# A graph-network kernel on one core: the one-hot matrices of the second layer are stored and loaded again in the last pass

## The chip, the cores and the metric

The kernel runs on 1 core of one Trainium2 chip, as one program with one launch. The metric is device time in microseconds (us), the median of three runs. TensorE is PE in the profile, VectorE is DVE, ScalarE is ACT, GpSimd is POOL and SyncE is SP.

## The reference

Four graph layers run one after the other on 3125 nodes with 256 features and 53125 edges sorted by destination, each with a norm ahead and a residual sum behind. Two layers matter here. The second layer (L1) sums, for every node, the projected rows of its edges' sources:

```python
h = xb @ weight
msg = norm[:, None] * h[src]
out = jax.ops.segment_sum(msg, dst, num_segments=N) + bias
```

The fourth layer (L3) is an attention layer with 4 heads of 64 features:

```python
s = x_l[src] + x_r[dst] + e_feat
s = jax.nn.leaky_relu(s, NEG_SLOPE)
alpha = jnp.einsum('ehc,hc->eh', s, att)
amax = jax.ops.segment_max(alpha, dst, num_segments=n)
ex = jnp.exp(alpha - amax[dst])
denom = jax.ops.segment_sum(ex, dst, num_segments=n)
alpha = ex / (denom[dst] + 1e-16)
out = jax.ops.segment_sum(alpha[..., None] * x_l[src], dst, num_segments=n)
```

## The kernel before

Edges are cut into 440 items of up to 128 edges, so that the destinations of an item all lie in one tile of 128 nodes. The one-hot matrix of an item says which edge belongs to which node of the tile. With edges on the partitions ("onehot", float32) it is the weight of a product that sums edge rows into node rows. With nodes on the partitions ("places", bfloat16) it is the weight of a product that spreads node rows to edges, the x_r[dst] above. Both can be made from five rows of terms (`terms_d`): a product with the constant `a5` gives the squared distance of edge and node, and relu(1 - distance) in the eviction is 1 or 0.

The second layer's edge pass (lines 1183 to 1314) goes over the items one by one. GpSimd gathers the source rows of an item into a ring of eight slots (L1191) and waits for the product of the item eight before. SyncE loads the edge attributes of four items at a time (L1203). VectorE makes the one-hot of item t + 4 (make_onehot, L1269) and then adds the product of item t into `acc` (L1304). TensorE does one float32 product an item (L1259; the trace shows two passes of each). ScalarE splits edge attributes into three parts now and then (L1221) and is idle otherwise.

The last pass (lines 1800 to 2260) is written out by hand in steps of two items; two steps are a quad, ten steps a group of 20 items. Each engine has one loop over the steps, and in each step the functions stand in a fixed order; `quads_at(s, n)` gives quad q in step s = 2q + n. For quad q:

- `far(q)` (PE, L1881), two steps ahead: a product of five rows of terms into bank 5, and `place(q)` (ACT, L2010): its eviction into `place_ring`.
- `sums(s)` (PE, L1905 to L1911): for each of the two items three products with places, one with the edge attributes, and in even steps one with the identity, which adds the gathered rows of x_l. In odd steps VectorE adds these rows in PSUM instead (`fill`, L2107).
- `bend(s)` (ACT, L2022, L2023): the evictions; then `scale_soft` (DVE, L2098) and `reduce_soft` (DVE, L2118) give the logits.
- Once a group, `mask`, `scans`, `states`, `top`, `turn_back`, `weights`, `deposit` and `rescale` find the running maxima and the exponentials. `states` (L2152) waits for TensorE's `spread_ends` (L1950).
- `near(q)` (PE, L1890), in step 2q + 17: four products of terms into bank 5, and `make_onehots(q)` (ACT, L2016): their eviction into `onehot`.
- `weigh(q)` (DVE, L2209) scales the gathered rows of three heads, `beside(q)` (ACT, L2068) those of the fourth, in step 2q + 18.
- `collect(t)` (PE, L1973): the product of the weighted rows with the one-hot, into bank 6 or 7, and `add(t)` (DVE, L2223): the sum into `acc`. Two items of a quad are collected in step 2q + 19 and two in step 2q + 20, and each is added one step later. In an odd step VectorE's order is add, fill, add, reduce.

The nodes' own edges (`own_turn`, `own_copy`, `own_sums`, `own_bend`, `own_scale`, `own_dot`) run in eight of the first twenty steps and after the last sums; own_turn (L1922) writes bank 5 in the first steps and waits there for the eviction of places. GpSimd gathers rows into 44 slots (L1811) and waits for the sums 22 items back and for weigh and beside 44 items back. SyncE loads edge attributes (L1824), terms (L1831, L1836) and masks (L1842).

Of the kernel before, what the change touches and what calls it, by code (L numbers as in the profile page):

```python
# [21 lines left out]
P = 128  # L22
NODES = 3125
EDGES = 53125
FEAT = 256
# [24 lines left out]
DVE_HEADS = 3  # L50
# [25 lines left out]
def build(nc, io, out):  # L76
# [51 lines left out]
    with ctx:  # L128
# [64 lines left out]
        terms_d = dram("terms_d", [TERMS, ITEMS * P], BF16)  # L193
        node_terms_d = dram("node_terms_d", [TERMS * P], BF16)
# [981 lines left out]
        FOLD_AT = 40  # L1176

# [7 lines left out]
        with nc.Block() as block:  # L1185
# [9 lines left out]
            def _(sp):  # L1195
                for dst, name in ((wbuf[:, :, 0:FEAT], "l2_w"), (wt2, "l2_wt"), (attn2[:], "l2_attn")):
                    sp.dma_start(dst, io[name]).then_inc(l2_loads, 16)
                sp.dma_start(row_b[:], io["l1_bias"].broadcast_to([P, FEAT])).then_inc(l2_loads, 16)
                for c in range(EDGE_CHUNKS):
                    slot = c % 2  # L1200
                    if c >= 2:
# [3 lines left out]
                                 ).then_inc(attrs_landed[slot], 16)  # L1205

            @block.scalar
            def _(act):
# [20 lines left out]
                for k in range(SPLITS):  # L1229
                    for n in range(3):  # L1230
                        part(k, n)
                    if k + 2 < SPLITS:
                        load_attrs(k + 2)
# [4 lines left out]
            def _(pe):  # L1238
# [9 lines left out]

                for t in range(ITEMS):
# [453 lines left out]
        terms = xs[0:TERMS, 5216:6240].bitcast(BF16).rearrange("p (w s e) -> p w s e", w=2, s=2)  # L1703
# [17 lines left out]
        front_in = [sem(f"front_in{u}") for u in range(2)]  # L1721
        back_in = [sem(f"back_in{u}") for u in range(2)]
        masks_in = [sem(f"masks_in{u}") for u in range(2)]
        far3 = sem("far3")
        placed3 = sem("placed3")
# [21 lines left out]
        near3 = sem("near3")  # L1747
        onehots3 = sem("onehots3")
# [13 lines left out]
        pair_rows = attr_parts_d.rearrange("b p c -> (b p c)").rearrange("(k g e) -> k g e", g=EDGE_TILES, e=P)  # L1762

# [34 lines left out]
        with nc.Block() as block:  # L1798
            @block.gpsimd
            def _(pool):  # L1800
                for t in range(ITEMS):
                    if t >= SLOTS // 2:
                        s = (t - SLOTS // 2) // 2
                        if s % 2 == 0:
                            pool.wait_ge(summed3, s + 1)
                        else:
                            pool.wait_ge(filled3, s // 2 + 1)
# [8 lines left out]
            def _(sp):  # L1816
# [11 lines left out]
                def load_front(q):  # L1828
                    if q >= 2:
                        sp.wait_ge(far3, q - 1)  # L1830
                    sp.dma_start(terms[:, 0, q % 2, :], terms_d[:, q * 4 * P:(q + 1) * 4 * P]).then_inc(front_in[q % 2], 16)  # L1831

                def load_back(q):
                    if q >= 2:
                        sp.wait_ge(near3, q - 1)
                    sp.dma_start(terms[:, 1, q % 2, :], terms_d[:, q * 4 * P:(q + 1) * 4 * P]).then_inc(back_in[q % 2], 16)  # L1836
# [7 lines left out]
                load_front(0)  # L1844
                load_attrs(0)
                load_attrs(1)
                load_front(1)
                for t in range(2, 8):
                    load_attrs(t)
                for k in range(2):  # L1850
                    load_masks(k)
                    load_back(k)
                load_front(2)
                for s in range(LAST_STEP + 1):
# [3 lines left out]
                    for q in quads_at(s, -6):  # L1858
                        if q >= 3:
                            load_front(q)  # L1860
                    for q in quads_at(s, 13):
                        if q >= 2:
                            load_back(q)
# [5 lines left out]
            def _(pe):  # L1869
                tiles = {}  # L1870

                def far(q):

                    pe.wait_ge(front_in[q % 2], 16 * (q // 2 + 1))
                    if q >= 1:
                        pe.wait_ge(placed3, q)
# [577 lines left out]
```

## Time and profile before

| | us |
|---|---|
| median of three runs | 2045.13 |
| lowest and highest | 2044.76, 2048.58 |
| the profiled execution | 2049.13 |
| its span in the trace | 2047.3 |

| engine | busy us | share of the span | instructions |
|---|---|---|---|
| PE (products) | 1464.2 | 72% | 8359 |
| DVE | 1483.5 | 72% | 3686 |
| ACT | 709.4 | 35% | 2010 |
| POOL | 1075.9 | 53% | 1237 |

Shares of busy time are averages over stages with different limits, so the profile has to be read stage by stage. In a row of a group, "busy" is the time in which at least one of its instructions ran, and the mean is that of one. Products are pipelined: a second may start while the first one's end is still shown, so the time that a stream of products takes is read from start to start. "Idle before" names what ended the engine's wait.

### The profile page before, as it was taken

What the parts mean: (1) busy time and instruction counts of PE and PEld (TensorE: products, weight loads), DVE (VectorE), ACT (ScalarE), POOL (GpSimd) and SP (SyncE); (2) the same over time, 40 slices, a digit from 0 to 9 for tenths busy, and PEclk for the clock granted to TensorE, in tenths of its full rate; (3) what the DMA queues carried; (4) which work ended last, traced back from release to release, by engine and by line L of the source; (5) the groups of instructions that cost most, each with busy time, mean ns of one, the idle gap of its engine ahead of it and who ended that gap; (6) DMA issues with size and microseconds to landing.
All of it is one profiled execution on the core that took longest, in us unless ns stands there. A gap on an engine that the chain in (4) does not pass through costs nothing. (4 is left out here: it accounts for less than half of the span.)

```text
span 2047.3 us, 36501 instructions
## 1 busy us (share of the span) xinstructions
PE 1464.2 (72%) x8359; PEld 914.0 (45%) x8359; DVE 1483.5 (72%) x3686; ACT 709.4 (35%) x2010; POOL 1075.9 (53%) x1237
## 2 busy tenths in 40 slices
PE   1755557666777767776556789888989898998840
PEld 0654445333333333333434455555555555555520
DVE  4787877665555555556466568888888888888789
ACT  0422246500000000002446445555555555555433
POOL 3255300277777777773270446666566666566233
PEclk9555555877777777677767899999999999999975
DMA  5567500355555555553431333343344443344121
GB/s 112 174 189 190 152 5 20 111 143 140 155 137 137 146 154 137 138 138 82 94 99 56 107 80 103 102 107 100 104 103 106 103 105 104 103 104 105 37 75 55
DMA packets 267262, 225.74 MB, mean 110 GB/s; under 512 B 166167, under 2 KB 232786, under 8 KB 266217
## 3 DMA queue, kind: packets, MB, share of 16 engines
q0 software_dynamic: 45328, 123.85, 22.1%
q1 hardware_dynamic: 205961, 82.96, 16.3%
q10 hardware_dynamic: 15808, 17.04, 2.5%
q8 instruction: 66, 1.08, 0.2%
q14 instruction: 99, 0.81, 0.1%
HBM read 188.15 MB, written 35.49 MB: 109 GB/s over the span
## 5 line engine op out<-in xcount | busy, mean ns | idle before, releaser
L1811 POOL DMA_INDIRECT arena<-l_table,src_idx x440 | 462.6, 1051 | 377.5 <-issue 121.3
L1191 POOL DMA_INDIRECT arena<-gcn_table,src_idx x440 | 418.8, 952 | 292.7 <-POOLq L1062 154.6
L1259 PE MATMUL banks<-arena,onehot 128*128 128x272 f32 x880 | 390.9, 566 | 171.5 <-issue 58.4
L1304 DVE TENSOR_TENSOR acc<-acc,banks 128x272 f32 x440 | 192.5, 438 | 237.5 <-PE banks L1259 233.7
L1259 PEld LDWEIGHTS banks<-arena,onehot 128*128 128x128 f32 x880 | 189.2, 254 | 372.7 <-DVE onehot L1269 173.1
L1973 PE MATMUL banks<-x,onehot 128*128 128x264 f32 x880 | 287.8, 425 | 58.0 <-DVE acc L2223 57.1
L2022 ACT ACTIVATE x<-banks 128x512 f32<-128x512 f32 (+1 forms) x233 | 138.9, 596 | 378.5 <-PE banks L1911 212.7
L1905 PE MATMUL banks<-xr_parts,place_ring 128*128 x1320 | 219.0, 278 | 20.0 <-issue 18.9
L1973 PEld LDWEIGHTS banks<-x,onehot 128*128 128x128 f32 x880 | 137.4, 189 | 158.5 <-issue 143.9
L2223 DVE TENSOR_TENSOR acc<-acc,banks 128x264 f32 x440 | 184.1, 418 | 27.0 <-PE banks L1973 22.9
L1221 ACT CAST xr_parts<-xr_parts 128x512 bf16<-128x512 f32 x26 | 16.1, 618 | 494.4 <-DVE xr_parts L1274 494.4
L1905 PEld LDWEIGHTS banks<-xr_parts,place_ring 128*128 128x128 bf16 x1320 | 125.9, 99 | 80.3 <-issue 30.9
L2098 DVE TENSOR_TENSOR x<-x,tile_col 128x1040 f32<-128x1040 f32 (+2 forms) x123 | 144.1, 1172 | 8.7 <-ACT x L2023 8.7
L1269 DVE TENSOR_SCALAR onehot<-iota_b,place_cols 128x128 f32<-128x128 bf16 x440 | 135.8, 309 | 13.7 <-ACT acc L1226 4.2
L1911 PE MATMUL banks<-arena,ident 128*128 128x260 f32 x440 | 136.3, 392 | 0.0
L831 PE MATMUL banks<-node_parts,place_ring 128*128 128x50 bf16 x1320 | 86.0, 215 | 69.3 <-DVE place_ring L859 66.8
L2118 DVE TENSOR_REDUCE wbuf<-x 128x16 f32<-128x1040 f32 x110 | 134.8, 1226 | 0.0
L2107 DVE TENSOR_TENSOR banks<-banks,arena 128x520 f32<-128x520 f32 x110 | 77.1, 701 | 65.9 <-PE banks L1908 65.9
L1908 PE MATMUL banks<-we_parts,place_ring 128*128 128x260 bf16 x440 | 121.4, 276 | 0.0
L2068 ACT ACTIVATE x<-arena,wbuf 128x64 f32<-128x64 f32 x440 | 116.9, 351 | 1.3 <-issue 1.3
L831 PEld LDWEIGHTS banks<-node_parts,place_ring 128*128 128x128 bf16 x1320 | 71.1, 114 | 80.7 <-issue 52.5
L2209 DVE TENSOR_TENSOR x<-arena,wbuf 128x768 f32<-128x768 f32 x110 | 103.3, 939 | 0.0
(376 smaller groups left out, 2443.5 us busy)
## 6 DMA issues: line engine op xcount, KB each, us to landing
acc<-src_rows_d SPq DMA_DIRECT2D x110, 128.0 KB, 3.7
acc<-dst_rows_d SPq DMA_DIRECT2D x110, 128.0 KB, 4.2
place_ring<-attr_parts_d SPq DMA_DIRECT2D x440, 32.0 KB, 2.0
attr_parts_d<-xr_parts ACTq DMA_DIRECT2D x26, 384.0 KB, 3.5
arena<-gcn_table,src_idx POOLq DMA_INDIRECT x440, 2.8
arena<-l_table,src_idx POOLq DMA_INDIRECT x440, 2.9
arena<-edge_attr_d SPq DMA_DIRECT2D x110, 32.0 KB
x<-terms_d SPq DMA_DIRECT2D x220, 5.0 KB
```

Of the source, the lines that this page charges most:

```text
L831: pe.matmul(bank[slot][:, u * VALS:(u + 1) * VALS], place_ring[:, slot, 0, e], node_parts[:, part, :], start=(part == 0), stop=(part == 2))
L1191: pool.indirect_dma_start(g_ring[:, t % RING, 0:FEAT], None, gcn_table, bass.IndirectOffsetOnAxis(ap=src_idx[:, t:t + 1], axis=0)).then_in ...
L1259: pe.matmul(bank[u % ACC_BANKS][:, 0:GCN_COLS], onehot[:, u, :], g_ring[:, u, :], start=True, stop=True).then_inc(summed1, 1)
L1269: dve.tensor_scalar(onehot[:, t % RING, :], iota_b[:], dst_col[:, t:t + 1], None, ALU.is_equal).then_inc(onehot1, 1)
L1304: dve.tensor_tensor(into, into, bank[t % ACC_BANKS][:, 0:GCN_COLS], ALU.add).then_inc(added1, 1)
L1811: pool.indirect_dma_start(slots[:, t % SLOTS, :], None, l3_table, bass.IndirectOffsetOnAxis(ap=src_idx[:, t:t + 1], axis=0)).then_inc(rows ...
L1905: pe.matmul(into, places, xr_parts[:, bass.ds(tiles[t // G][t % G], 1), k, :].rearrange("p a f -> p (a f)"), start=(k == 0), stop=False)
L1911: ins = pe.matmul(into, ident[:], slots[:, t % SLOTS, :], start=False, stop=True)
L1973: pe.matmul(bank[6 + t % 2][:, 0:OUT_COLS], onehot[:, t % 8, :], weighted[:, t % 8, :], start=True, stop=True).then_inc(collected3, 1)
L2022: act.activation(into[:, :, :, 0:HEAD_DIM], sums[:, :, 0:FEAT].rearrange("p i (h d) -> p i h d", h=HEADS), ACT.Relu)
L2098: return dve.tensor_tensor(rows, rows, att_cols.unsqueeze(1).broadcast_to([P, n, L3_COLS]), ALU.mult)
L2223: dve.tensor_tensor(into, into, bank[6 + t % 2][:, 0:OUT_COLS], ALU.add).then_inc(added3, 1)
```

## The change

In the second layer's pass, SyncE stores each four one-hots that VectorE made (256 KB, `onehots_d`). There also, TensorE now does the far product (one for four items, in the middle of them), ScalarE evicts it into `place_ring` as places, and SyncE stores that (128 KB, `places_d`). make_onehot waits for the store of the one-hots that lay in its slot. In the last pass, SyncE loads places and one-hots in place of the terms; far, place, near and make_onehots are gone there. Bank 5 is free from the first steps on, so collect goes round three banks (5, 6, 7) and waits for the addition three items back, not two. The identity product adds the gathered rows in three of four steps, and `fill` remains where s % 4 is 3. VectorE weighs two heads and ScalarE two.

```diff
-DVE_HEADS = 3
+DVE_HEADS = 2
...
+                    if c >= 2:
+                        sp.wait_ge(far1, c - 1)
+                    sp.dma_start(far_terms[:, slot, :], terms_d[:, c * CHUNK_EDGES:(c + 1) * CHUNK_EDGES]).then_inc(far_in[slot], 16)
+                    sp.wait_ge(onehot1, (c + 1) * CHUNK)
+                    sp.dma_start(onehots_d[c, :, :], onehot[:, slot * CHUNK:(slot + 1) * CHUNK, :].rearrange("p u n -> p (u n)")
+                                 ).then_inc(onehots_out[slot], 16)
+                    if c >= 1:
+                        store_places(c - 1)
...
+                def place(c):
+
+                    act.wait_ge(far1, c + 1)
+                    if c >= 2:
+                        act.wait_ge(places_out[c % 2], 16 * (c // 2))
+                    act.activation(place_ring[:, c % 2, 0, :], bank[4 + c % 2][:, :], ACT.Relu, bias=ones[:, 0:1], scale=-1.0).then_inc(placed1, 1)
...
+                    if t % CHUNK == 2:
+                        far(t // CHUNK)
...
                     if t >= RING:
                         dve.wait_ge(summed1, t - RING + 1)
+                        dve.wait_ge(onehots_out[t // CHUNK % 2], 16 * (t // RING))
...
+        def filled_by_dve(s):
+            return s % 4 == 3
...
+                def load_places(q):
                     if q >= 2:
+                        sp.wait_ge(summed3, 2 * q - 2)
+                    sp.dma_start(place_ring[:, q % 2, 0, :], places_d[q, :, :]).then_inc(places3_in[q % 2], 16)
+
+                def load_onehots(q):
+                    if q >= 4:
+                        sp.wait_ge(collected3, 4 * q - 12)
+                    sp.dma_start(onehots_of(q).rearrange("p u n -> p (u n)"), onehots_d[q, :, :]).then_inc(onehots3_in[q % 4], 16)
...
+                    for q in quads_at(s, -3):
+                        if q >= 2:
+                            load_places(q)
+                    if 2 <= s < 6:
+                        load_onehots(s - 2)
                     for q in quads_at(s, 13):
-                        if q >= 2:
-                            load_back(q)
+                        if q >= 4:
+                            load_onehots(q)
...
-                    pe.wait_ge(placed3, q + 1)
+                    pe.wait_ge(places3_in[q % 2], 16 * (q // 2 + 1))
...
-                        ins = pe.matmul(into, attrs_turned[:, t // 4 % 2, t % 4, :], we_parts[:], start=False, stop=s % 2 == 1)
-                        if s % 2 == 0:
+                        ins = pe.matmul(into, attrs_turned[:, t // 4 % 2, t % 4, :], we_parts[:], start=False, stop=filled_by_dve(s))
+                        if not filled_by_dve(s):
...
-                    if t >= 2:
-                        pe.wait_ge(added3, t - 1)
-                    pe.matmul(bank[6 + t % 2][:, 0:OUT_COLS], onehot[:, t % 8, :], weighted[:, t % 8, :], start=True, stop=True
+                    if t >= 3:
+                        pe.wait_ge(added3, t - 2)
+                    elif t == 0:
+                        pe.wait_ge(own_bent, OWN_FIRST)
+                    pe.matmul(bank[5 + t % 3][:, 0:OUT_COLS], onehots_of(q)[:, t % 4, :], weighted[:, t % 8, :], start=True, stop=True
                               ).then_inc(collected3, 1)
...
-                    if s % 2 == 1 and s < PAIR_STEPS:
+                    if filled_by_dve(s) and s < PAIR_STEPS:
                         fill(s)
```

VectorE in the last pass, from a weigh (L2209) over the next odd step to the next scale_soft (L2098), before (`x` holds the weighted rows and the bent sums, `wbuf` the shares and the logits, `arena` the gathered rows; an ISA row sets the address of the addition behind it):

```order
L2209 TENSOR_TENSOR x<-arena,wbuf 128x4x192
L2223 ISA
L2223 TENSOR_TENSOR acc<-acc,banks 128x264
L2107 TENSOR_TENSOR banks<-banks,arena 128x2x260
L2223 ISA
L2223 TENSOR_TENSOR acc<-acc,banks 128x264
L2118 TENSOR_REDUCE wbuf<-x 128x4x4
L2223 ISA
L2223 TENSOR_TENSOR acc<-acc,banks 128x264
L2098 TENSOR_TENSOR x<-x,tile_col 128x1040
```

The same stretch of the changed kernel, in a quad whose odd step has s % 4 = 1:

```order
L2216 TENSOR_TENSOR x<-arena,wbuf 128x4x128
L2230 ISA
L2230 TENSOR_TENSOR acc<-acc,banks 128x264
L2230 ISA
L2230 TENSOR_TENSOR acc<-acc,banks 128x264
L2125 TENSOR_REDUCE wbuf<-x 128x4x4
L2230 ISA
L2230 TENSOR_TENSOR acc<-acc,banks 128x264
L2105 TENSOR_TENSOR x<-x,tile_col 128x1040
```

The fill between the two additions is gone, and the weigh has 128 columns an item in place of 192.

TensorE in the last pass, the end of an odd step and the start of the next, before:

```order
L1905 MATMUL banks<-xr_parts,place_ring 128x260
L1908 MATMUL banks<-we_parts,place_ring 128x260
L1890 MATMUL banks<-a,x 128x128 x4
L1973 MATMUL banks<-x,onehot 128x264 x2
L1180 TENSOR_LOAD item_tile
```

The same place in the changed kernel, for an odd step with s % 4 = 1:

```order
L1935 MATMUL banks<-xr_parts,place_ring 128x260
L1938 MATMUL banks<-we_parts,place_ring 128x260
L1941 MATMUL banks<-arena,ident 128x260
L2004 MATMUL banks<-x 128x264 x2
L1188 TENSOR_LOAD item_tile
```

The four near products are gone, and the identity product (L1941) stands in the odd step; in even steps the far product (L1881) that stood ahead of the two collects is gone. (The last row of each fence loads the tiles of the next group's items.)

SyncE in the second layer's pass, before:

```order
L1197 DMA wbuf<-in_l_w 128x2x256
L1197 DMA xr_parts<-in_l_wt 128x512
L1197 DMA attn<-in_l_attn 128x4
L1198 DMA row_b<-in_l_bias 128x256
L1203 DMA arena<-edge_attr_d 128x4x16 x110
```

One chunk of four items of the changed kernel, from the store of the chunk before it:

```order
L1223 DMA onehots_d<-onehot 128x512
L1216 DMA arena<-edge_attr_d 128x4x16
L1221 DMA xr_parts<-terms_d 5x512
L1223 DMA onehots_d<-onehot 128x512
L1210 DMA places_d<-place_ring 128x512
```

The load of attributes now stands behind a store of one-hots, and a chunk has four transfers in place of one.

## Rows read from the trace of the kernel before

**Rows 1.** Stretches: us; PE, PEld, DVE, ACT, POOL busy; clock, DMA share, GB/s.

```profile
391.00:951.00 560.00, 391.84 (x888) 190.90 (x888) 313.05 (x916) 29.01 (x40) 418.78 (x440) 0.74 0.52 142
1152.00:1228.00 76.00, 66.71 (x390) 43.33 (x391) 44.56 (x59) 29.19 (x82) 41.81 (x41) 0.94 0.39 100
1300.00:1800.00 500.00, 449.20 (x2580) 281.26 (x2579) 433.76 (x837) 262.82 (x828) 305.11 (x291) 0.99 0.40 104
```

**Rows 2.** The second layer's gathers by line; below, its products (busy, mean ns | idle).

```profile
L1191 POOL DMA_INDIRECT arena<-gcn_table,src_idx x440: 942/946/1302, 391.2 to 947.1; - x147
...
  issue: 69.2, 227
...
DMA to landing us min/median/max: 2.6/2.8/5.9
...
L1259 PE MATMUL banks<-arena,onehot 128*128 128x272 f32 x880 | 390.9, 566 | 171.5 <-issue 58.4 <-DVE onehot L1269 51.9 <-DVE acc L1304 24.2
```

**Rows 3.** Timeline of PE: the first products of two even steps, one group apart.

```profile
1500.37 0.50 PE L1905 MATMUL banks<-xr_parts,place_ring 128*128 x3
...
1534.66 0.50 PE L1905 MATMUL banks<-xr_parts,place_ring 128*128 x3
```

**Rows 4.** Who waited for whom, 1300 to 1850 us: us, times, longest.

```profile
PE banks L1973 <- DVE acc L2223: 41.3, 127, 0.5
DVE banks L2107 <- PE banks L1908: 36.1, 48, 0.8
...
DVE from_left L2152 <- PE banks L1950: 16.9, 16, 1.1
```

**Rows 5.** Timeline of PE in one even step and the next odd step's start.

```profile
1507.97 0.60 PE L1911 MATMUL banks<-arena,ident 128*128 128x260 f32 x2
1508.41 0.50 PE L1905 MATMUL banks<-xr_parts,place_ring 128*128 x3
...
1508.86 0.60 PE L1911 MATMUL banks<-arena,ident 128*128 128x260 f32 x2
...
1509.70 1.16 PE L1973 MATMUL banks<-x,onehot 128*128 128x264 f32 x4
1510.70 0.50 PE L1905 MATMUL banks<-xr_parts,place_ring 128*128 x3
```

**Rows 6.** Groups of the last pass: busy us, mean ns of one | idle before.

```profile
L1811 POOL DMA_INDIRECT arena<-l_table,src_idx x440 | 462.6, 1051 | 377.5 <-issue 121.3 <-DVE x L2209 77.7 <-POOLq L1440 77.6
...
L2098 DVE TENSOR_TENSOR x<-x,tile_col 128x1040 f32<-128x1040 f32 (+2 forms) x123 | 144.1, 1172 | 8.7 <-ACT x L2023 8.7
...
L1911 PE MATMUL banks<-arena,ident 128*128 128x260 f32 x440 | 136.3, 392 | 0.0
...
L2068 ACT ACTIVATE x<-arena,wbuf 128x64 f32<-128x64 f32 x440 | 116.9, 351 | 1.3 <-issue 1.3
L2209 DVE TENSOR_TENSOR x<-arena,wbuf 128x768 f32<-128x768 f32 x110 | 103.3, 939 | 0.0
...
L2016 ACT ACTIVATE onehot<-banks,ones 128x512 f32<-128x512 f32 x110 | 77.2, 702 | 3.7 <-PE banks L1890 3.7
L2107 DVE TENSOR_TENSOR banks<-banks,arena 128x520 f32<-128x520 f32 x110 | 77.1, 701 | 65.9 <-PE banks L1908 65.9
...
L1890 PE MATMUL banks<-a,x 5*128 5x128 bf16 x440 | 43.3, 217 | 0.4 <-ACT place_ring L2010 0.4
L1881 PE MATMUL banks<-x,a 5*128 5x512 bf16 x110 | 43.2, 392 | 8.2 <-DMA x<-terms_d 8.2
```

**Rows 7.** Who waited for whom, 1150 to 1230 us.

```profile
PEld banks L1922 <- ACT place_ring L2010: 9.8, 8, 1.3
```

**Rows 8.** DMA: a queue (packets, MB, share of 16 engines); two issues (KB, us to landing).

```profile
q10 hardware_dynamic: 15808, 17.04, 2.5%
...
acc<-dst_rows_d SPq DMA_DIRECT2D x110, 128.0 KB, 4.2
...
attr_parts_d<-xr_parts ACTq DMA_DIRECT2D x26, 384.0 KB, 3.5
```

More of the change, by code:

```diff
@@ L1176, in build @@
         FOLD_AT = 40
+        far_terms = spare[0:TERMS, 5632:5632 + 4 * P].bitcast(BF16).rearrange("p (s e) -> p s e", s=2)
+        far_in = [sem(f"far_in{u}") for u in range(2)]
+        far1 = sem("far1")
+        placed1 = sem("placed1")
+        onehots_out = [sem(f"onehots_out{u}") for u in range(2)]
+        places_out = [sem(f"places_out{u}") for u in range(2)]
         def item_tiles(eng, t0, n, table=None, top=NODE_TILES - 1):
@@ L1205, in _ @@
                                  ).then_inc(attrs_landed[slot], 16)
+                    if c >= 2:
[6 more added lines that the diff above has]
+                        store_places(c - 1)
+                store_places(EDGE_CHUNKS - 1)
+                for u in range(2):
+                    sp.wait_ge(onehots_out[u], 16 * EDGE_CHUNKS // 2)
+                    sp.wait_ge(places_out[u], 16 * EDGE_CHUNKS // 2)
             @block.scalar
@@ L1226, in _ @@
                 act.copy(acc[:, :, 0:FEAT], h[:]).then_inc(own_rows_in, 1)
+                def place(c):
[3 more added lines that the diff above has]
+                    act.activation(place_ring[:, c % 2, 0, :], bank[4 + c % 2][:, :], ACT.Relu, bias=ones[:, 0:1], scale=-1.0).then_inc(placed1, 1)
                 load_attrs(0)
                 load_attrs(1)
[L1229 to L1233, printed above, removed]
+                for c in range(EDGE_CHUNKS):
+                    for k in range(SPLITS):
+                        for n, at in enumerate((0, 16, 26)):
+                            if (k * SPLIT_STEP + at) // CHUNK == c:
+                                part(k, n)
+                                if n == 2 and k + 2 < SPLITS:
+                                    load_attrs(k + 2)
+                    place(c)
                 for u in range(2):
@@ L1247, in fold, with far @@
                     ins.then_inc(folded, 1)
+                def far(c):
+                    pe.wait_ge(far_in[c % 2], 16 * (c // 2 + 1))
+                    if c >= 2:
+                        pe.wait_ge(placed1, c - 1)
+                    pe.matmul(bank[4 + c % 2][:, :], a5[:], far_terms[:, c % 2, :], start=True, stop=True).then_inc(far1, 1)
                 for t in range(ITEMS):
@@ L1870, in _ @@
                 tiles = {}
[L1872 to L1876, printed above, removed]
-                    if 2 <= q <= OWN_FIRST + 1:
-                        pe.wait_ge(own_copied, q - 1)
-                    if q >= 10:
-                        pe.wait_ge(onehots3, q - 9)
-                    pe.matmul(bank[5][:, :], a5[:], terms[:, 0, q % 2, :], start=True, stop=True).then_inc(far3, 1)
-                def near(q):
-                    pe.wait_ge(back_in[q % 2], 16 * (q // 2 + 1))
-                    if q >= 1:
-                        pe.wait_ge(onehots3, q)
-                    pe.wait_ge(placed3, min(q + 10, QUADS))
-                    for j in range(4):
-                        ins = pe.matmul(bank[5][:, j * P:(j + 1) * P], terms[:, 1, q % 2, j * P:(j + 1) * P], a5[:], start=True, stop=True)
-                    ins.then_inc(near3, 1)
                 def sums(s):
@@ L1983, in _ @@
                         own_sums(o)
-                    for q in quads_at(s, -2):
-                        if q >= 1:
-                            far(q)
-                    for q in quads_at(s, 17):
-                        near(q)
                     for q in quads_at(s, 19):
@@ L2222, in add @@
                         dve.wait_ge(acc_zero, 1)
[L2223 removed]
+                    dve.tensor_tensor(into, into, bank[5 + t % 3][:, 0:OUT_COLS], ALU.add).then_inc(added3, 1)
                 for s in range(LAST_STEP + 1):
```

84 lines of the change are left out of this document (29 added, 55 removed).

## Prediction

> **What bounds the kernel now.** I read the stretches of the two passes that the change touches first, then who waits for whom in each, then the timeline of one group of twenty items. The span is 2047.3 us and the profiled execution took 2049.13 us, 4.0 us over the median of 2045.13; the sum below is made against 2049.1, and 4.0 is taken off at the end.
>
> The second layer's edge pass is the 560 us from 391 to 951 [rows 1]. GpSimd issues 440 gathers there, median 0.946 us, and sits idle 69.2 us 227 times before them, 0.305 us each [rows 2]: 1.25 us a gather. First to last gather is 391.2 to 947.1, 555.9 us, and 439 x 1.25 is 549. So GpSimd's pace is the pass: TensorE is busy 392 us of it, VectorE 313, ScalarE 29, the DMA engines 0.52.
>
> The last pass starts about 1152. In its steady middle TensorE is busy 449 of 500 us and VectorE 434 [rows 1]. Ten steps make one group; the same row returns after 1534.66 - 1500.37 = 34.29 us [rows 3]. VectorE is busy 433.8 / 500 x 34.29 = 29.75 us of that. In 550 us (16.04 groups) it waited 36.1 us for the sums that it fills and 16.9 us for the ends of the scans [rows 4], 2.25 and 1.05 us a group; the other 1.24 us are small pieces. TensorE in turn waited 41.3 us for VectorE's additions into `acc`, 2.6 us a group [rows 4]: collect(4q+1) needs bank 7 or 6 empty, and the addition that empties it stands behind fill(s) on VectorE. So the two hold each other up, and neither is full.
>
> **Steady part of the last pass, VectorE.** 110 fills become 55: 2.5 a group at 0.701 us [rows 6], 1.75 us. The weighing falls from 768 to 512 columns. No row has 512; the fill's 520 take 0.701 us and 768 take 0.939 [rows 6], 0.96 ns a column, so 0.69 us. The bounds are 0.63 (in proportion, 0.939 x 512 / 768) and 0.70 (the 520-column row), and I take the fit, as 520 is close: 5 x 0.246 = 1.2 us a group. Neighbours overlap by some 0.08 us, so I count 2.85 off: 26.9 us busy. The wait for the ends (1.05) and the 1.24 stay. The waits for sums were 2.25: with half the fills at most half should be left, and TensorE, no longer held by the additions, comes earlier; between 0 and 2.25 I take 0.5. Together 29.7 us a group, 4.6 us less. The ends: 2.9 us less if that wait stays whole, 6.3 if it and the 1.24 vanish.
>
> **The same, TensorE.** It loses far and near, 43.2 + 43.3 us [rows 6] or 3.9 us a group. It gains 110 identity products: one with its second pass takes 0.44 us from start to start (1507.97 to 1508.41 [rows 5]), 0.62 by busy time (136.3 us over 220 [rows 6]): 2.2 to 3.1 us a group. From starts, an item costs 0.89 with the identity and 0.45 without, two collects 1.00 [rows 5]. A quad then has four items, three identities and four collects: 5.1 us, 25.5 a group, below 29.7. From above, its busy time now, 449.2 / 500 x 34.29 = 30.8, less 3.9 plus 3.1 gives 30.0, and that counts the tails of products with nothing behind them. The third bank takes the additions off its path: collect(t) now waits for t-3's addition, which is ahead of the fill. So TensorE stays just under VectorE, and is late next if VectorE gains more than I count.
>
> **The same, others.** GpSimd needs 20 x 1.25 = 25.0 us a group, and gathers here take 1.051 us in the mean against 0.946 [rows 2, 6], 2.1 us a group more: 27.1, covered by 29.7 with little to spare. ScalarE loses 110 evictions for one-hots and as many alike for places, 77.2 us each, and gets twice the 116.9 us of weighing [rows 6]; it is busy 263 of 500 us [rows 1], so nothing. SyncE issues two loads a quad as before, but 128 KB and 256 KB in place of two of 5 KB. The one-hots are asked for six steps (17 us) before their use. The places are asked for when sums(2q-3) is done and used by sums(2q); between lie three pairs of collects, one even and one odd step, 3 x 1.0 + 1.8 + 0.9 = 5.7 us at the least [rows 5]. The slowest landing of a load of 128 KB is 4.2 us [rows 8]; behind SyncE's other issues it just fits.
>
> With 200 steps (20 groups) of this kind: -92 us.
>
> **Start and end of the last pass.** In the first 19 steps own_turn waited 9.8 us for evictions of places in bank 5 [rows 7], and ten far products of 0.39 go; ten identity products come (4.4 us): -9.3, of which I take -8, between -4 (half of the waits comes back as others) and -14 (the identities fall into waits). The first sums now need a 128 KB load in place of a 5 KB load, a product and an eviction: 0. In the tail ten near groups and lighter weighings go: -4, between 0 and -8.
>
> **The second layer's pass.** TensorE gets 110 products of 0.39 us (43 us) beside 168 us of slack, ScalarE 110 evictions of 0.70 us (77 us) beside 530. VectorE's make_onehot now waits for a store; the store is issued once item 4c+3's one-hot is made and needed five items (6.25 us) later, and the longest store on record, 384 KB, lands in 3.5 us [rows 8]. The loads of edge attributes stand behind these stores on SyncE, but wait for a product that comes later than the one-hot the store waits for. The DMA engines: ScalarE's queue moved 17.04 MB in 2.5% of 16 x 2047 us [rows 8], 48 us a MB; a chunk's 393 KB is 18.9 us over 16 engines, 1.2 us in every 5, so 0.52 becomes 0.76. A gather lands after 2.8 us, at the longest 5.9 [rows 2]; with eight slots, 0.95 us of issue, 0.3 of gap and 1.13 for its two products of 0.566 [rows 2], the ring holds until 8 x 1.25 - 2.4 = 7.6 us. So GpSimd keeps its 1.25: 0, up to +10. The last stores land after the last product: +3.
>
> **Sum.** -92 - 8 - 4 + 3 = -101: 1948 on the profiled execution, **1944 us** on the median. Ends: -58 - 4 + 10 = -52 (1993) and -126 - 14 - 8 = -148 (1897).
>
> **Rivals.**
> *The stores starve the gathers (slower).* From a landing of 7.6 us the ring of eight is empty when TensorE wants it, and the pass runs at (landing + 2.4) / 8 an item. It eats the whole gain at 1.25 + 104 / 440 = 1.49 us an item, a landing of 9.5 us; at 11 us the pass is 186 us longer and the kernel takes about 2127. For it: the longest landing, 5.9 us, is twice the median while ScalarE's stores are bursts too. Against: 0.76 is no full engine. In the Trainium skill, "DMA: Bandwidth & Descriptors", Issuing engines are not separate DMA queues, transfers of all queues run on the same 16 engines and interleave, which is this rival's mechanism; the 2.8 to 5.9 us agree in direction, and no row here shows 0.76 with gathers.
> *The places come late.* If their load lands 1 us beyond its 5.7 us window, TensorE waits once a quad, 100 us in 100 quads, and the gain is gone: about 2040. The 4.2 us row is a broadcast, and the window is met by it; the added traffic speaks for it.
> *GpSimd becomes the bound.* Gathers beside VectorE's operations on two SBUF operands stretch (1.051 against 0.946). If each weighing (0.69 us) and each scaling (1.17 [rows 6]) stalled a gather for its whole length, GpSimd would need 25.0 + 5 x 1.86 = 34.3 us a group, no less than now: 2045 - 8 - 4 + 3 = 2036. Against: by the same count today it would need 25.0 + 5 x 2.11 = 35.6, more than the 34.29 measured, and it is busy 305 of 500 us. That full block is what the Trainium skill's "SBUF — State Buffer", Who interferes with whom, states for operations with two SBUF inputs against GpSimd's reads; by that rule the pass gains nothing, and the rows bear out a part of it only.
>
> **Chances.** Forecast (1897 to 1993) 0.72. Starved gathers 0.10, of which 0.07 end slower. Late places 0.08 (half under 2041). GpSimd 0.06. The rest, 0.04, is spread. The range is 1900 to 2010: it holds the forecast's cases and the milder half of the others. A measurement of this kernel tells 0.2%, 4 us, from no change. Faster 0.85, within 0.2% 0.05, slower 0.10.
>
> **What would show it.** In the changed profile the period of a group falls from 34.3 to about 29.7 us; VectorE's wait for the sums falls from 36 to about 8 us in 550 us, TensorE's wait for the additions to near 0; gathers of the second layer's pass still follow each other at 1.25 us, with landings under 7 us, and the DMA share there is near 0.76; own_turn's wait is gone. I am wrong if the group stays over 31.5 us, if the second layer's pass grows by over 10 us, or if TensorE waits for places.

## The result: 65 us faster, a third less than forecast

The changed kernel takes 1981.35 us (median of 4 runs, 1979.87 to 1983.63) against 2046.86 for the kernel before (the three runs above and a fourth): a ratio of 0.967, with a 95% interval from 0.966 to 0.969. It is faster, and inside the range, but 37 us over the 1944 that I forecast. The profiled executions took 1983.63 and 2049.13 us, 65.5 us apart where the sum said 101.

Laid side by side, the two traces differ by stage as follows (first gather, last gather, and the first product of a step of the last pass):

| stretch | before, us | after, us | difference | forecast |
|---|---|---|---|---|
| start to the second layer's first gather | 391.2 | 391.8 | +0.6 | 0 |
| first to last of its gathers | 555.9 | 558.0 | +2.1 | 0 |
| last gather to the last pass's sums 0 | 205.6 | 208.3 | +2.7 | +3 |
| sums 0 to sums 20 | 77.0 | 68.5 | -8.5 | -8 |
| sums 20 to sums 219 | 686.8 | 629.4 | -57.4 | -92 |
| sums 219 to the last addition, and the rest | 130.8 | 125.1 | -5.7 | -4 |

One line misses, the steady part of the last pass: at -57.4 it lies just outside the -58 to -126 that I had given it. Every other line came within 3 us. The two stretches of the changed kernel, beside [rows 1] (us; PE, PEld, DVE, ACT, POOL busy; clock, DMA share, GB/s):

```profile
391.00:951.00 560.00, 405.59 (x993) 204.06 (x993) 310.59 (x916) 102.27 (x149) 421.25 (x440) 0.76 0.75 219
1300.00:1800.00 500.00, 434.69 (x2568) 322.60 (x2569) 431.27 (x880) 266.70 (x1054) 352.39 (x316) 0.99 0.63 174
```

In the second layer's pass the DMA share is 0.75, as forecast, and the gathers keep their pace; their landings, 2.8 us at the median before [rows 2], are now:

```profile
L1199 POOL DMA_INDIRECT arena<-gcn_table,src_idx x440: 942/946/1452, 391.8 to 949.8; - x147
...
DMA to landing us min/median/max: 2.7/3.4/6.2
```

In the last pass TensorE and VectorE are no fuller than they were, at 435 and 431 of 500 us. The group of ten steps is read from PE's timeline, at the first products of steps 40 and 200, 16 groups apart:

```profile
1289.90 0.41 PE L1935 MATMUL banks<-xr_parts,place_ring 128*128 x2 [0.83 <-issue]
...
1797.28 0.53 PE L1935 MATMUL banks<-xr_parts,place_ring 128*128 x3 [0.77 <-issue]
```

That is 507.38 / 16 = 31.71 us; the same two steps before stand at 1299.88 and 1852.28, 34.53 us. VectorE's work in a group is 431.27 / 500 x 31.71 = 27.4 us, close to the 26.9 I had counted. So its work did go down, and the group did not follow. Who waited for whom from 1300 to 1850 us, beside [rows 4] (us, times, longest):

```profile
ACT x L2034 <- PE banks L1941: 228.4, 97, 5.3
...
PE banks L2004 <- ACT x L2083: 33.8, 56, 1.2
PE banks L2004 <- DVE acc L2230: 23.7, 20, 1.3
...
DVE banks L2114 <- PE banks L1938: 21.4, 26, 0.9
DVE acc L2230 <- PE banks L2004: 20.3, 20, 1.6
...
DVE from_left L2159 <- PE banks L1978: 10.8, 9, 1.3
```

TensorE's longest wait is a new one: its collects (L2004) wait for ScalarE's copy of the shares (L2083), the end of `beside`. And ScalarE's bends (L2034) in turn wait for TensorE's sums (L1941). Two stretches of the timeline show what stands ahead of that copy. Here rows of ACT, PE and DVE in one even step and the odd step behind it:

```profile
1546.35 0.60 ACT L2034 ACTIVATE x<-banks 128x512 f32<-128x512 f32 x1 [3.73 <-PE banks L1941]
...
1546.89 2.02 ACT L2081 ACTIVATE x<-arena,wbuf 128x64 f32<-128x64 f32 x8
...
1548.81 0.21 ACT L2083 COPY x<-wbuf 128x32 f32<-128x32 f32 x1
1549.01 0.60 ACT L2034 ACTIVATE x<-banks 128x512 f32<-128x512 f32 x1
...
1549.36 1.13 PE L2004 MATMUL banks<-x 128*128 128x264 f32 x4 [0.38 <-ACT x L2083]
...
1550.18 0.43 DVE L2230 TENSOR_TENSOR acc<-acc,banks 128x264 f32 x1 [0.79 <-PE banks L2004]
1550.32 0.50 PE L1935 MATMUL banks<-xr_parts,place_ring 128*128 x3
...
1552.29 0.60 ACT L2034 ACTIVATE x<-banks 128x512 f32<-128x512 f32 x1 [2.62 <-PE banks L1941]
...
1554.75 0.21 ACT L2083 COPY x<-wbuf 128x32 f32<-128x32 f32 x1
...
1555.20 1.13 PE L2004 MATMUL banks<-x,onehot 128*128 128x264 f32 x4 [1.06 <-DVE acc L2230]
```

Follow it round. The even step's bend starts at 1546.35. Eight weighings stand behind it, and the copy ends at 1549.02, 2.67 us after the bend began. The odd step's collect begins 0.34 later. The next even step's sums follow the collect at 1550.32 (0.96), and when they are done the next bend starts, at 1552.29 (1.97). That is a **ring of two engines**: 2.67 + 0.34 + 0.96 + 1.97 = 5.94 us a quad here. In the mean of quads 30 to 94 the four links are 2.67, 0.26, 1.38 and 2.05, together 6.36; the third is longer than here, as TensorE's once-a-group products stand in it. Links that go round must add up to the period; what makes these its cause is that they hold hardly any slack. The first is 2.66 or 2.67 in every quad, the second 0.25 at the least, and in the third and fourth TensorE is idle 0.16 us a quad in the mean. Before the change the second was 0.69 in the mean and that idle time 0.45. VectorE's addition at 1550.18 waits in the ring's wake; it does not make it.

The last row needs care: there the wait is put down to an addition, but the copy ended at 1554.96, 0.24 us before. In quads 30 to 94 the first collect starts 0.25 us after ScalarE's copy at the least, and 0.25 at the median; in 63 of the 65 it starts within 0.35. So ScalarE opens nearly every quad, also where the waits name VectorE. Before the change that distance was 0.45 us at the median, and within 0.35 in 24 of 65. ScalarE's rows of an even step of that kernel, in the step of [rows 5]:

```profile
1509.49 0.60 ACT L2022 ACTIVATE x<-banks 128x512 f32<-128x512 f32 x1 [2.87 <-PE banks L1911]
...
1510.03 0.70 ACT L2010 ACTIVATE place_ring<-banks,ones 128x512 bf16<-128x512 f32 x1
1510.61 1.06 ACT L2068 ACTIVATE x<-arena,wbuf 128x64 f32<-128x64 f32 x4
1511.57 0.21 ACT L2070 COPY x<-wbuf 128x32 f32<-128x32 f32 x1
```

From the bend's start to the copy's end these are 2.29 us, against 2.67 now: the eviction of the places (0.58 from its start to the next one) left this stretch, and four more weighings (0.96) came into it.

### The profile page after: what moved, and what is told of

It reads as the page before. It is cut to its first block and busy times, and to the rows that moved or that the text cites. A ratio compares the mean times of both kernels' runs of the same rounds, so it can differ in the third digit from the quotient of the medians.

```text
span 1981.1 us, 36827 instructions
## 1 busy us (share of the span) xinstructions
PE 1408.6 (71%) x8139; PEld 954.0 (48%) x8139; DVE 1420.9 (72%) x3631; ACT 758.1 (38%) x2340; POOL 1109.8 (56%) x1237
## 5 line engine op out<-in xcount | busy, mean ns | idle before, releaser
L1862 POOL DMA_INDIRECT arena<-l_table,src_idx x440 | 490.5, 1115 | 286.9 <-issue 121.3
L1304 PE MATMUL banks<-arena,onehot 128*128 128x272 f32 x880 | 367.1, 547 | 159.1 <-DVE onehot L1315 63.0
L1304 PEld LDWEIGHTS banks<-arena,onehot 128*128 128x128 f32 x880 | 193.4, 251 | 304.5 <-DVE onehot L1315 110.1
L2034 ACT ACTIVATE x<-banks 128x512 f32<-128x512 f32 (+1 forms) x233 | 138.9, 596 | 330.7 <-PE banks L1941 288.9
L1258 ACT ACTIVATE place_ring<-banks,ones 128x512 bf16<-128x512 f32 x110 | 75.6, 687 | 429.6 <-PE banks L1290 426.3
L2081 ACT ACTIVATE x<-arena,wbuf 128x64 f32<-128x64 f32 x880 | 222.2, 342 | 3.0 <-PE banks L2004 1.5
L1941 PE MATMUL banks<-arena,ident 128*128 128x260 f32 x660 | 202.4, 389 | 0.0
L2105 DVE TENSOR_TENSOR x<-x,tile_col 128x1040 f32<-128x1040 f32 (+2 forms) x123 | 144.7, 1176 | 21.5 <-ACT x L2035 21.5
L2004 PE MATMUL banks<-x,onehot 128*128 128x264 f32 x448 | 125.8, 405 | 38.3 <-ACT x L2083 20.4
L2004 PE MATMUL banks<-x 128*128 128x264 f32 x432 | 118.2, 397 | 34.7 <-ACT x L2083 19.2
L2004 PEld LDWEIGHTS banks<-x,onehot 128*128 128x128 f32 x448 | 82.0, 195 | 69.0 <-issue 58.1
L2004 PEld LDWEIGHTS banks<-x 128*128 128x128 f32 x432 | 77.3, 190 | 62.4 <-issue 52.5
```

The source lines that it names most:

```text
L1304: pe.matmul(bank[u % ACC_BANKS][:, 0:GCN_COLS], onehot[:, u, :], g_ring[:, u, :], start=True, stop=True).then_inc(summed1, 1)
L1862: pool.indirect_dma_start(slots[:, t % SLOTS, :], None, l3_table, bass.IndirectOffsetOnAxis(ap=src_idx[:, t:t + 1], axis=0)).then_inc(rows ...
L1941: ins = pe.matmul(into, ident[:], slots[:, t % SLOTS, :], start=False, stop=True)
L2004: pe.matmul(bank[5 + t % 3][:, 0:OUT_COLS], onehots_of(q)[:, t % 4, :], weighted[:, t % 8, :], start=True, stop=True).then_inc(collected3, 1)
L2034: act.activation(into[:, :, :, 0:HEAD_DIM], sums[:, :, 0:FEAT].rearrange("p i (h d) -> p i h d", h=HEADS), ACT.Relu)
L2081: act.activation(weighted[:, t % 8, d], slots[:, t % SLOTS, d], ACT.Identity, scale=shares3[:, g % 2, 4 * k + j, hd:hd + 1])
```

## The theories

- **T1**, from the rows above: the weighing moved to ScalarE ends too late for the collects, and the ring sums, bend, weighing, copy, collect sets the group. My sum had this work at nothing.
- **T2**: GpSimd's gathers set it, 20 x (1.115 + 0.305) = 28.4 us a group with the stretched mean of 1.115 us. That is less than 31.71, and from 1300 to 1850 us the changed kernel has no row in which TensorE or VectorE waits for a gathered row.
- **T3**: VectorE still sets it, by its fills and additions and their coupling with TensorE.

The kernel before was run again beside each set of experiments and had medians of 2050.06 (first four experiments), 2052.32 (next four) and 2054.52 us (last three), so kernels of different sets are compared by their ratios. There is no e6. "Group" is the distance from step 40 to step 200 over 16, as above; "copy" counts the quads of 65 in which the collect starts within 0.35 us of ScalarE's copy.

| kernel | us | ratio to before (95%) | group, us | copy |
|---|---|---|---|---|
| before | 2046.86 | | 34.53 | 24 |
| after | 1981.35 | 0.9671 (0.9657 to 0.9685) | 31.71 | 63 |
| e1 three heads | 1946.02 | 0.9497 (0.9473 to 0.9522) | 29.86 | 19 |
| e2 early weighing | 1917.70 | 0.9363 (0.9336 to 0.9389) | 28.50 | 7 |
| e3 no fills | 1975.28 | 0.9649 (0.9623 to 0.9675) | 31.44 | 62 |
| e4 two banks | 1994.79 | 0.9732 (0.9705 to 0.9760) | 32.17 | 58 |
| e5 early, no fills | 1923.18 | 0.9359 (0.9339 to 0.9380) | 28.41 | |
| e7 fills in odd steps | 1983.49 | 0.9661 (0.9638 to 0.9683) | 31.99 | 64 |
| e8 early, fills in odd steps | 1935.49 | 0.9439 (0.9403 to 0.9476) | 29.26 | |
| e9 loads alone | 2033.34 | 0.9905 (0.9887 to 0.9923) | 34.11 | 25 |
| e10 stores doubled | 2057.53 | 1.0016 (0.9995 to 1.0037) | | |
| e11 doubled, two queues | 2010.32 | 0.9803 (0.9764 to 0.9843) | | |
| e12 early, every eighth fill | 1920.45 | 0.9361 (0.9323 to 0.9398) | 28.48 | |

## Experiments

**e1, three heads on VectorE.** One part of the change undone.

```diff
-DVE_HEADS = 2
+DVE_HEADS = 3
```

> VectorE weighs three heads again, as in the kernel before; the rest of the change stays. T1 (the late weighing of ScalarE holds the collects back): TensorE's wait of the collects for ScalarE's copy, 29.8 us in 1300 to 1800 after the change, falls under 8, VectorE's busy row grows by 1.25 us in each group, and the time falls by 13 to 25 us against the changed kernel (1956 to 1968). T2 (GpSimd's gathers set the pace): within 5 us of the changed kernel. T3 (VectorE's own work, its fills and adds set the pace): 1.25 us x 22 groups, 20 to 30 us longer (2001 to 2011).

35 us less than the changed kernel, though VectorE works more. T1 had the sign, but 35 lies beyond its 13 to 25; T3 expected the opposite sign. In this kernel the head moved from VectorE to ScalarE cost time.

**e2, the weighing one step earlier.** The eight activations move; the copy, now in `shares_beside` with the wait for `deposited3`, and the amount of work stay.

```diff
-                    act.wait_ge(deposited3, g + 1)
...
                     for g in groups_at(s, 17):
                         weights(g)
+                    for q in quads_at(s, 17):
+                        beside(q)
                     for q in quads_at(s, 18):
-                        beside(q)
+                        shares_beside(q)
```

> ScalarE's eight weighings of a quad are issued one step earlier, behind the bend of the odd step; only the copy of the shares stays where it was. Nothing else changes, VectorE's work least of all. T1: the collects' wait for ScalarE falls from 29.8 us to under 8, the group of ten steps goes from 31.5 us towards 29.7, and the time falls by 20 to 38 us (1943 to 1961). T2: GpSimd waits for the same copy less, but its own 28.4 us of a group bound the gain: at most 10 us. T3: the wait changes its name and the time stays within 6 us.

1917.70, 64 us less and again beyond T1's interval (20 to 38). T1's prices went by the waits that name ScalarE, 29.8 us in 500; the copy opens nearly every quad, as above. Now it ends 1.56 us ahead of the collect at the median, and TensorE's waits for it are gone. First the group's two ends in PE's timeline, then the weighings of the whole span by line (busy us, mean ns of one), then the waits from 1300 to 1750 us:

```profile
1279.37 0.53 PE L1935 MATMUL banks<-xr_parts,place_ring 128*128 x3 [0.84 <-ACT x L2035]
...
1735.43 0.41 PE L1935 MATMUL banks<-xr_parts,place_ring 128*128 x2 [0.79 <-ACT x L2035]
```

```profile
L2080 ACT ACTIVATE x<-arena,wbuf 128x64 f32<-128x64 f32 x880 | 222.2, 341 | 2.3 <-PE banks L2004 1.5
```

```profile
PE banks L2004 <- issue: 15.7, 24, 1.0
...
DVE acc L2235 <- DVE acc L2235: 8.4, 38, 0.6
...
PE banks L2004 <- DVE acc L2235: 4.7, 8, 0.9
...
DVE banks L2119 <- PE banks L1938: 3.1, 10, 0.4
```

The same 880 weighings take the same 222.2 us as after the change. **Not how much ScalarE does, but where the weighings stand in its order** cost these 64 us. T2 falls too: it gave at most 10 us. At 28.50 us the gathers' mean is back at 1.052 us, with the gaps 20 x (1.052 + 0.305) = 27.1 us a group, and TensorE waits 0.2 us in 400 for a gathered row.

**e3, no fill by VectorE.**

```diff
-            return s % 4 == 3
+            return False
```

> No fill by VectorE is left: TensorE adds the gathered rows by the identity product in every odd step, not in every second one. VectorE loses 2.5 fills and their waits for TensorE (1.24 us) in a group of ten steps, TensorE gains 5 products of about 0.57 us. T1: the late weighing remains, TensorE gets more in front of it; the time changes by -10 to +15 us. T3: the group falls by 2 to 3 us, the time by 40 to 60 us. T2: within 6 us.

0.9649 against 0.9671, and the intervals overlap: some 5 us, inside T1's -10 to +15 (and T2's 6), where T3 wanted 40 to 60. VectorE's busy time from 1300 to 1800 falls to 413 us, and the group is 31.44.

**e4, two banks for the collects.**

```diff
-                    if t >= 3:
-                        pe.wait_ge(added3, t - 2)
+                    if t >= 2:
+                        pe.wait_ge(added3, t - 1)
...
-                    pe.matmul(bank[5 + t % 3][:, 0:OUT_COLS], onehots_of(q)[:, t % 4, :], weighted[:, t % 8, :], start=True, stop=True
+                    pe.matmul(bank[6 + t % 2][:, 0:OUT_COLS], onehots_of(q)[:, t % 4, :], weighted[:, t % 8, :], start=True, stop=True
```

> The collects get two banks again instead of three, so that each waits for the add two places before it. It prices the third bank, which the change gained by giving up the place and one-hot products' bank. T1: the collects are late by ScalarE, and less room behind them costs more: 10 to 40 us longer, the wait of TensorE for the adds (22.5 us in 1300 to 1800) grows. T3: the adds already follow the collects one by one, 0 to 8 us longer. T2: within 6 us.

13 us longer (1994.79), in T1's interval: the third bank is worth about 0.6%, here behind ScalarE's lateness.

**e5, e8, e12: early weighing with other shares of fills** (none; all odd steps; every eighth step, where the changed kernel has every fourth). **e7: the changed kernel with fills in all odd steps.** Each is the one line of e3 with another condition, with `fills_to` to match.

> The changed kernel with VectorE's fills back in all odd steps, as before the change; loads, two-head weighing and three banks stay. It prices the term of the fills: my sum gave them 1.75 us of VectorE's work and 1.75 us of its waits in a group, 3.5 x 22 = 77 us. If that term held: 55 to 80 us longer (2036 to 2061). T1 (ScalarE's late copy sets the group, VectorE has 4 us of it spare): 0 to 35 us longer, as the fills first use up the time in which VectorE waits.

> Early weighing, and VectorE's fills back in all odd steps. On the changed kernel these fills cost nothing that can be told (1983 against 1981). If ScalarE's late copy was what covered them: with the copy in time VectorE's own work shows, 2.5 fills of 0.70 us more in a group, 28.5 to about 30.2, and the time is 30 to 45 us over the early version's 1918 (1948 to 1963); with the waits for TensorE that I had counted as well, up to 77 us (1995). If the fills cost nothing for another reason (TensorE loses as much as VectorE gains): within 8 us of 1918.

e7 measured 0.9661 against the changed kernel's 0.9671. Behind ScalarE's ring, fills cost nothing that can be told, and taking half of them away gained nothing either. With the ring gone (e8 against e2) they cost 0.0076, 16 us, less than the 30 to 45 expected. From 1300 to 1700 us VectorE is busy 386 of 400 there, 28.2 us of a group of 29.26, against 27.0 of 28.50 in e2: its work grew by 1.2 us a group, not 1.75, and its gaps shrank from 1.5 to 1.0.

> Early weighing as in the second experiment, and no fill by VectorE as in the third. It asks what sets the early version's group of 28.5 us: VectorE, busy 26.9 of it, or TensorE, busy 93% of the window. VectorE: it loses 2.5 fills of 0.70 us in a group, the group falls to about 26.8 and the time by 30 to 40 us against the early version's 1918 (1878 to 1888). TensorE: it gains 5 identity products of 0.38 us in a group, 1.9 us, and the time grows by 0 to 40 us (1918 to 1958).

> Early weighing, and VectorE fills in every eighth step only, between the early version (every fourth; VectorE busy 95%, TensorE 93%) and the one without fills (TensorE busy 100%). If the two engines' work alone sets the group: both come to 26.0 and 27.6 us, the group falls from 28.5 to about 27.7 and the time by 10 to 20 us (1898 to 1908). If what is left is the hand-over between them in each step: within 6 us of 1918.

Both are level with e2 (0.9359 and 0.9361 against 0.9363), and the groups are 28.41, 28.48 and 28.50. The stretch from 1300 to 1700 us, of e2, then of e5, then of e12 (columns as above):

```profile
1300.00:1700.00 400.00, 374.99 (x2283) 283.82 (x2284) 378.97 (x780) 237.71 (x938) 293.20 (x281) 1.00 0.69 193
```

```profile
1300.00:1700.00 400.00, 398.38 (x2437) 311.53 (x2436) 362.50 (x748) 242.01 (x947) 294.00 (x283) 1.00 0.70 193
```

```profile
1300.00:1700.00 400.00, 387.91 (x2359) 296.79 (x2358) 370.24 (x761) 239.87 (x944) 294.29 (x281) 1.00 0.69 193
```

Without fills TensorE is full by its busy time (398 of 400), which counts the tails of its products. With a quarter VectorE has 379 and TensorE 375, with an eighth 370 and 388: neither is full, and still the group is the same. For e2 and e12 the time came out as the expectation of hand-overs had it. That hand-overs are the cause is not shown by it. The traces name one candidate: a quad's first collect starts within 0.35 us of the end of VectorE's weighing (L2221) in 34 of 65 quads of e2, in 16 of e12 and in 13 of e5. No run moved that weighing, so what sets these groups stays open.

**e9, the loads alone.** Three heads, fills in every odd step and two banks, as before the change; only the one-hots and places come from DRAM (the edits of e1, e4 and e7 together).

> The loads alone: one-hots and places come from DRAM, but VectorE weighs three heads, fills in every odd step and the collects have two banks, all as before the change. TensorE loses the place and one-hot products (45 us of 400), ScalarE their two evictions. If these products and their waits held the group up: it falls from 34.3 towards VectorE's busy 29.75 plus 1.5, and the time by 40 to 65 us against the kernel before (1980 to 2005). If VectorE's work and its coupling with TensorE through fills and adds set it: by 0 to 25 us (2020 to 2045), and the gain of the change came from the work moved off VectorE.

0.9905, some 19 us less. So taking the products and evictions out is by itself worth under a third of the changed kernel's gain, and the group is still 34.11. The waits from 1300 to 1700 us point at the additions and fills, as [rows 4] do:

```profile
PE banks L2004 <- DVE acc L2230: 62.2, 106, 1.2
...
DVE banks L2114 <- PE banks L1938: 22.7, 35, 0.8
```

Against this run e1 has two differences only, the third bank and fills in every fourth step for every second. It takes 0.0408 less in ratio, 84 us, its group is 29.86, and the collects hardly wait for additions any more (e1, 1300 to 1750 us):

```profile
PE banks L2004 <- DVE acc L2230: 1.7, 8, 0.3
```

So the change adds up from three steps: the loads -19 us (e9), bank and fills together -84 (e9 to e1), the second head on ScalarE +36 (e1 to the changed kernel). With three heads on VectorE, bank and fills were not priced apart.

**e10, every store twice; e11, the second copies from ScalarE's queue.** The second copies are read by nothing; the waits for the stores count both.

```diff
+                    sp.dma_start(places_e[c, :, :], place_ring[:, c % 2, 0, :]).then_inc(places_out[c % 2], 16)
...
+                    sp.dma_start(onehots_e[c, :, :], onehot[:, slot * CHUNK:(slot + 1) * CHUNK, :].rearrange("p u n -> p (u n)")
+                                 ).then_inc(onehots_out[slot], 16)
```

> The changed kernel with each block of one-hots and places stored twice, the second copies to DRAM that nothing reads: 110 x 384 KB more beside the second layer's gathers, as much as the change added. If the stores run beside the gathers for nothing (the forecast): within 8 us of the changed kernel, the pass from its first to its last gather within 5 us of its 558. If they take the gathers' rate (the rival of starved gathers): 42 MB at the pass's 219 GB/s, up to 190 us longer, and at a quarter of that price 40 us or more.

With the first set of stores the pass grew by 2 us; the second costs the kernel 0.0345 in ratio, 71 us. The pass from its first to its last gather goes from 558.0 to 623.5 us. What it waits for is not what the rival had in mind: not gathered rows, but the small loads of edge attributes. First the pass as one stretch, then who waited for whom in it:

```profile
391.00:1025.00 634.00, 417.46 (x998) 235.37 (x998) 306.26 (x918) 103.02 (x150) 420.83 (x440) 0.71 0.84 262
```

```profile
PE banks L1309 <- DMA arena<-edge_attr_d: 216.6, 62, 16.2
POOL arena L1201 <- PE banks L1309: 122.3, 172, 4.4
```

SyncE issues each of these loads behind the stores of the block before. After the change TensorE already waits 37.5 us for them in this pass (17.2 before), which the gathers' pace covers.

In e11 these two lines stand in ScalarE's loop instead, as `act.dma_start`, behind `place(c)` and waits for the same one-hots and places.

> The doubled stores of the tenth experiment, with the second copies issued from ScalarE, so that they go by its queue and not by SyncE's, on which the edge_attr loads wait their turn behind the stores. The bytes and TensorE's work are the same. If the 74 us are the order of one queue: TensorE's wait for edge_attr (217 us in the pass) falls to that of the changed kernel (37.5) and the time to within 15 us of it (1975 to 1996). If they are the rate that all transfers share: the pass stays at over 620 us and the time over 2040.

Between the two, so neither expectation held: of the 71 us, 44 come back (1.0016 to 0.9803), and the pass is 580.6 us at a DMA share of 0.90. But TensorE's wait for the attributes hardly fell (216.6 to 193.4 us, where one queue's order alone would have given 37.5), and VectorE now waits for ScalarE's stores:

```profile
391.00:975.00 584.00, 389.82 (x986) 220.56 (x987) 303.11 (x909) 104.02 (x150) 420.10 (x440) 0.75 0.90 282
```

```profile
PE banks L1311 <- DMA arena<-edge_attr_d: 193.4, 62, 16.4
...
DVE onehot L1322 <- DMA onehots_e<-onehot: 144.9, 77, 6.2
```

So of the 66 us in the pass 43 came from SyncE having all the stores, and 23 stay with the stores on two engines. Whether the 43 us are the loads' place behind the stores, SyncE's time to issue two stores more a block (0.43 and 0.45 us in its timeline) or the other moment at which ScalarE issues them, these two runs do not separate. In the Trainium skill, "DMA: Bandwidth & Descriptors", Issuing engines are not separate DMA queues, says that starting transfers from several engines saves only the issuing time, usually small. Here the same stores took less time (262 to 282 GB/s), and the saving was 0.39 us a block, about what one of those issues takes.

## Why the prediction was right, and where it was not

- **The step that failed: ScalarE.** I wrote that it "loses 110 evictions for one-hots and as many alike for places", gets twice the weighing, is busy 263 of 500 us, "so nothing". That is a busy share, and the path needed a delay: from the bend of the even step to the end of the copy. That stretch grew from 2.29 to 2.67 us, where the copy already ended only 0.45 us ahead of the collect at the median, 0.25 of it the hand-over itself. e1 takes the second head off it: -35 us. e2 puts the weighings one step earlier: -64 us. Both confirm it, e2 without changing any engine's work. The total stayed in the range because the range was wide and the other terms came as counted, not because the steady term held.
- **VectorE's work held, its worth did not.** 27.4 us a group against 26.9. The waits for sums went from 2.25 to 21.4 / 17.3 = 1.2 us (550 us are 17.3 groups of 31.71), not to 0.5: the sums were late with the ring. With the ring gone they are 3.1 us in 450, 0.2 a group, and the wait for the ends, which I had kept at 1.05, has no row over 3 us. So the 29.7 us a group that I forecast would have been passed, at 28.5, had the weighing been in time.
- **The fills were over-priced.** I counted 3.5 us a group for them, 77 us in the pass. With the third bank in place they are worth nothing in the changed kernel (e7) and 16 us without the ring (e8 against e2). That the two engines held each other up was right all the same: with three heads on VectorE, bank and fills together are worth 84 us (e9 against e1), more than the fills' 77.
- **TensorE just under VectorE, late next.** In the changed kernel that could not be seen. In e2 it is so by busy time, 375 against 379 of 400 us, and in e5 TensorE's is 398.
- **Ramp, tail, stores, the second layer's pass** came to -8.5, -5.7, +2.7 and +2.1 us against -8, -4, +3 and 0. For the pass I had counted 227 gaps before gathers, 69.2 us; 212 more, 68.9 us, are put down to TensorE's product. At 0.325 us each they are hardly longer than the others' 0.305, so the 1.25 us a gather stands. The 3.5 and 4.2 us of [rows 8], which I took for the longest landings, are medians; VectorE waited for a store of one-hots 0.3 us, once.
- **The rivals.** *Starved gathers*: landings at 6.2 us at most, and the pass keeps its pace. But e10 shows that the room was one more set of stores at most, and that what fails first is a load on the same queue, which I had set aside as coming late enough. *Late places*: TensorE waited for them once, 9.9 us at the pass's start; the first sums came 4.85 us after the first gather in both kernels. *GpSimd the bound*: not at 31.71 us, nor at 28.50, where it needs 27.1. The rule of the Trainium skill, "SBUF — State Buffer", Who interferes with whom, that I weighed there, did not decide the time: with a full block my sum had 34.3 us a group, measured were 31.71 and 28.50; the gathers stretched in part, as below.
- I had named a group over 31.5 us as the sign of being wrong. It was 31.71, and the reason is ScalarE. The two waits that I had named as signs did not fall as far either: VectorE's for the sums to 21.4 us in 550, not 8, and TensorE's for the additions to 23.7, not near 0.

## What to carry to other kernels

Work that goes to an engine with idle time is not free if something waits for its end: measure how long before its use the result was ready (here 0.2 us beyond the hand-over), not how busy the engine is, and look for an earlier place in its order. When a trace shows several engines waiting for each other and none full, walk once round from a row back to the same row; if the links hold no idle time, the cheapest link to move is the one that has no input left to wait for. What a term is worth depends on what stands beside it: here half of the fills was worth nothing behind the ring, 16 us without it, and bank and fills together 84 us with three heads. Price it again after each step.

The early weighing, the changed kernel with one block of instructions moved, takes 1917.70 us: 0.936 of the kernel before and 3.2% less than the changed one.

## What the runs showed that I had not expected

The last pass's gathers got longer in the kernel whose collects were late. By line, over the whole span, after the change and then with the early weighing (busy us, mean ns of one, idle before):

```profile
L1862 POOL DMA_INDIRECT arena<-l_table,src_idx x440 | 490.5, 1115 | 286.9 <-issue 121.3 <-POOLq L1486 78.6 <-ACT x L2083 58.3
```

```profile
L1862 POOL DMA_INDIRECT arena<-l_table,src_idx x440 | 462.8, 1052 | 251.8 <-issue 98.5 <-POOLq L1486 78.3 <-DVE x L2221 35.2
```

Before the change it was 1051 ns [rows 6], and the shortest ones take 940 ns in all of them. VectorE runs the same operations after the change as with the early weighing, so the 63 ns are not the amount of its work. The trace shows what the long gathers meet. Of those from 1300 to 1700 us after the change, 252 in all, 69 took over 1.1 us. The scaling (L2105) ran beside 56 of these and the weighing (L2216) beside 52, in the mean of the 69 for 0.66 and 0.31 us of a gather; in the mean of the 162 gathers of at most 0.96 us it is 0.07 and 0.03. With the early weighing the long ones are 54 of 280. That it is the ring, which releases the gathers (58.3 us of waits for L2083) at another moment of VectorE's round, is likely from these rows; no run moved the gathers alone.
